# Expert tiles placed part by part, norm and routing moved off VectorE, and unit products taken out, in a top-k attention and mixture-of-experts block

## The diff under test

The common list of slots goes. Each engine has its own table, `PLACED`, of where the parts of a hidden tile ("up", "down", "linear", "tanh", "product", "weigh") and of the chunk work stand among its pieces. Fewer of them stand behind the last search step.

Moved from VectorE: the normalisation of three quarters of the input, the gate rows, the broadcast of c and the second modulation; for the chunks 0 to 2 the residual sum (now a unit-matrix product in front of the projection, x2 copied by ScalarE with its sum), the statistics (ScalarE's squares with a sum, GpSimd's scaling and power), the scaling, all of the routing but the largest logit, the two largest and their indices, and the final sum (a unit-matrix product, copied by ScalarE). The tail's routing stays on VectorE for the most part.

The hidden biases are now put into the bank by a bf16 product of the biases (in three bf16 parts) with a picking matrix, so that ScalarE copies all three thirds of a tile's bank in one instruction of 384 columns without a bias; the routing weights are split into three bf16 parts too and spread by a bf16 product. Buffers: WORK three deep instead of two, LEFT two instead of three, fe four deep, fu, ft and fh three.

All unit products of the chunks 0 to 2 and those in front of the score tiles 13 to 27 are left out.

```diff
--- before.py
+++ after.py
...
+LINEAR = 4
+HIDDEN = 3
+PARTS = 3
...
-SLOTS = FT + 3
-SLOTS_IN = {7: (0, 0, 0, 2), 8: (1, 1, 1, 1), 9: (1, 0, 0, 0), 10: (1, 1, 2, 1), 11: (1, 1, 1, 3), 12: (1, 2, 2, 1), 13: (1, 4, 0, 1), 14: (1, 0, 1, 4), 15: (2, 2, 0, 1)}
-SLOTS_LATE = (2, 1, 1, 0, 1, 0, 2)
-
-
-KEEP_BUSY = {('c', 0): 6, ('x', 0): 1, ('h', 0): 3, ('k', 0): 2, ('hidden', 2): 5, ('norm', 2): 8, ('hidden', 1): 4, ('hidden', 0): 4, ('hidden', 3): 3, ('out', 3): 2, ('norm', 3): 3, ('route', 0): 5, ('rows', 0): 3, ('route', 1): 3, ('rows', 1): 3, ('t', 0): 3, ('t1', 0): 2, ('t2', 0): 2, ('s3', 0): 1, ('s5', 0): 1, ('s9', 0): 2, ('s10', 0): 2, ('s11', 0): 2, ('scores', 13): 1, ('scores', 14): 1, ('scores', 15): 1, ('scores', 16): 1, ('scores', 17): 1, ('scores', 18): 1, ('scores', 19): 1, ('scores', 20): 1, ('scores', 21): 1, ('scores', 22): 1, ('scores', 23): 1, ('scores', 24): 1, ('scores', 25): 1, ('scores', 26): 1, ('scores', 27): 1}
-
-
-CHUNK_WORK = {(5, 2): (('project', 0),), (6, 0): (('root', 0),), (6, 3): (('norm', 0),), (7, 0): (('router', 0),), (9, 1): (('project', 1),), (9, 3): (('root', 1),), (10, 1): (('norm', 1),), (10, 3): (('router', 1),), (13, 1): (('project', 2),), (13, 2): (('root', 2),), (14, 0): (('norm', 2),), (14, 1): (('router', 2),), (15, 1): (('gather', 12), ('gather', 13)), (15, 3): (('gather', 14),)}
-
-BESIDE = {1: ((4, 'inputs', 0),), 6: ((22, 'norm', 0),), 7: ((4, 'scale', 0), (19, 'logits', 0), (30, 'route', 0)), 9: ((29, 'norm', 1),), 10: ((8, 'scale', 1),), 11: ((0, 'logits', 1), (17, 'route', 1)), 12: ((9, 'finish', 0),), 14: ((0, 'norm', 2), (9, 'scale', 2), (13, 'logits', 2), (16, 'route', 2), (29, 'finish', 1))}
-
-
-SLOTS_FIRST = ()
+
+
+KEEP_BUSY = {('c', 0): 6, ('x', 0): 1, ('h', 0): 3, ('k', 0): 2, ('out', 3): 2, ('norm', 3): 3, ('hidden', 3): 3, ('t', 0): 3, ('t1', 0): 2, ('t2', 0): 2, ('s3', 0): 1, ('s5', 0): 1, ('s9', 0): 2, ('s10', 0): 2, ('s11', 0): 2}
+
+
+
+
+PLACED = {
+    "PE": {
+        (3, 1): "bias", (5, 6): "project0", (5, 20): "norm0", (7, 1): "rows0", (7, 9): "up", (7, 15): "up", (8, 0): "up",
+        (8, 5): "up", (8, 15): "down", (8, 19): "down up down up down", (9, 5): "project1", (9, 9): "down up",
+        (9, 10): "norm1", (9, 15): "down", (10, 0): "down up", (10, 5): "up up rows1", (10, 19): "down up down up down",
+        (11, 5): "up up down", (11, 19): "down down up up", (12, 5): "down up up down", (12, 19): "down down up down up up",
+        (13, 2): "project2", (13, 5): "down", (13, 7): "norm2", (13, 19): "down rows2 down", (14, 2): "up up",
+        (14, 4): "gather12", (14, 5): "up up down", (14, 9): "down", (14, 15): "up up down up up down up up down up",
+        (15, 5): "gather13 down down up down up up", (15, 6): "down", (15, 15): "down up up down up down up down down",
+        (15, 18): "down", (15, 20): "gather14", (16, 1): "down down", (16, 7): "down",
+    },
+    "ACT": {
+        (2, 20): "bias", (5, 5): "project0 lift0", (5, 8): "square0", (5, 18): "norm0", (6, 0): "router0", (7, 0): "rows0",
+        (7, 9): "linear", (7, 20): "tanh linear", (8, 9): "tanh linear linear", (8, 13): "tanh tanh",
+        (8, 20): "linear linear tanh", (9, 1): "project1", (9, 4): "lift1", (9, 5): "square1", (9, 9): "tanh linear norm1",
+        (9, 10): "tanh", (9, 13): "router1", (9, 20): "linear", (10, 4): "rows1", (10, 9): "tanh linear",
+        (10, 13): "linear tanh tanh", (10, 20): "linear linear tanh tanh", (11, 9): "linear linear", (11, 13): "tanh tanh",
+        (11, 20): "finish0 linear linear tanh tanh", (12, 9): "linear linear", (12, 13): "tanh tanh linear",
+        (12, 20): "tanh linear linear project2", (13, 0): "lift2", (13, 1): "square2", (13, 5): "norm2", (13, 6): "tanh",
+        (13, 9): "tanh router2", (13, 15): "rows2", (13, 20): "linear linear tanh tanh",
+        (14, 10): "linear linear tanh tanh linear linear linear tanh linear tanh tanh linear",
+        (14, 16): "tanh finish1 linear linear tanh linear",
+        (15, 10): "tanh tanh tanh linear linear linear linear tanh tanh tanh linear", (15, 21): "tanh tanh linear",
+        (16, 3): "tanh",
+    },
+    "POOL": {
+        (1, 18): "zero1 zero2", (2, 18): "bias zero3", (3, 18): "gates", (4, 18): "attention",
+        (5, 21): "spread2 sel lift0 experts0 root0 experts1", (6, 16): "router0 spread3 pick0", (7, 16): "product",
+        (8, 16): "weigh product weigh product product weigh weigh",
+        (9, 16): "product product weigh lift1 root1 weigh product weigh router1",
+        (10, 16): "pick1 product weigh product product weigh weigh",
+        (11, 16): "product product weigh weigh product product weigh weigh",
+        (12, 16): "product product weigh weigh product product weigh weigh product",
+        (13, 16): "weigh product product lift2 root2 weigh router2 weigh pick2",
+        (14, 13): "product product weigh weigh product product weigh weigh product product product weigh weigh weigh product",
+        (15, 13): "weigh product product product weigh product weigh weigh weigh product product product weigh weigh weigh product product",
+        (16, 8): "weigh weigh product weigh",
+    },
+}
+
+BESIDE = {6: ((18, 'logits', 0), (31, 'route', 0)), 9: ((18, 'logits', 1), (26, 'route', 1)), 13: ((11, 'logits', 2), (16, 'route', 2))}
...
+def shares(H):
+
+    yield "probs", H
+    yield "left", H
+    if H % TILES:
+        yield "weighed", H - 1
...
+        for k in range(PAIR, TILES):
+            yield from shares(TILES * LAST + k)
+        yield "values", LAST
+        for what in ("project", "root", "norm", "router", "scores"):
+            yield what, FINAL
+        yield "finish", FINAL - 1
...
+def ordered(engine, st):
+
+    placed = PLACED[engine]
+    at = 0
+    for piece in pieces(st):
+        yield from named(placed.get((st, at), ""))
+        yield piece
+        at += 1
+    yield from named(placed.get((st, at), ""))
+
...
-        WORK = sb("WORK", [P, TURNS, TILES, N])
+        WORK = sb("WORK", [P, DEEP, TILES, N])
         SHIFT = sb("SHIFT", [P, DEEP, TILES, N])
-        LEFT = sb("LEFT", [P, DEEP, TILES, N], BF16)
+        LEFT = sb("LEFT", [P, TURNS, TILES, N], BF16)
...
+            pool.tensor_scalar(nmean1[:, 1:NQ], meanvar1[:, 1:NQ, 0], -1.0, 1.0, ALU.mult, ALU.mult).then_inc(s["nmean1"], 1)
+            pool.wait_ge(s["nmean1"], 1)
+            pool.wait_ge(s["rstd1"], 2)
+            for q in range(1, NQ):
+                pool.tensor_scalar(xn1[:, q, :], xin[:, q, :], nmean1[:, q:q + 1], rstd1[:, q:q + 1], ALU.add, ALU.mult)\
+                    .then_inc(s["ln1"], 1)
...
+            def split_scores(c):
+
+                pool.tensor_copy(rparts[:, 0, :], score[:, :]).then_inc(s["split"], 1)
+                pool.wait_ge(s["split"], SPLIT * c + 1)
+                pool.tensor_tensor(rlow[:, :], score[:, :], rparts[:, 0, :], ALU.subtract).then_inc(s["split"], 1)
+                pool.wait_ge(s["split"], SPLIT * c + 2)
+                pool.tensor_copy(rparts[:, 1, :], rlow[:, :]).then_inc(s["split"], 1)
+                pool.wait_ge(s["split"], SPLIT * c + 3)
+                pool.tensor_tensor(rparts[:, 2, :], rlow[:, :], rparts[:, 1, :], ALU.subtract).then_inc(s["split"], 1)
+
+            def last_scores():
+
+                pool.wait_ge(s["rexp_done"], NC_)
+                pool.wait_ge(s["inverse"], 1)
+                pool.tensor_scalar(score[:, :], rexp[:, :], rinv[:, :], 1.0, ALU.mult, ALU.mult).then_inc(s["last_score"], 1)
+                pool.wait_ge(s["last_score"], 1)
+                split_scores(FINAL)
+
+            def zero(block):
...
+            def minus_mean(c):
+
+                pool.wait_ge(s["lifted"], c + 1)
+                pool.tensor_scalar(nmean2[:, :], sum2[:, :], -1.0 / D, 1.0, ALU.mult, ALU.mult).then_inc(s["ln2"], 1)
+
+            def scale_2(c):
+
+                pool.wait_ge(s["squared"], c + 1)
+                pool.tensor_scalar(var2[:, :], ssq2[:, :], 1.0 / D, EPS, ALU.mult, ALU.add).then_inc(s["ln2"], 1)
+                pool.wait_ge(s["ln2"], 3 * c + 2)
+                pool.tensor_tensor(rstd2[:, :], var2[:, :], minus_half[:, 0:1], ALU.pow).then_inc(s["ln2"], 1)
+                pool.wait_ge(s["ln2"], 3 * c + 3)
+                pool.tensor_scalar(xn2[:, :], x2[:, c, :], nmean2[:, :], rstd2[:, :], ALU.add, ALU.mult).then_inc(s["xn2_done"], 1)
+
+            PICKS = 6
+
+            def biased_scores(c):
+
+                pool.wait_ge(s["rexp_done"], c + 1)
+                pool.tensor_tensor(rinv[:, :], rtotal[:, :], minus_one[:, 0:1], ALU.pow).then_inc(s["pick"], 1)
+                pool.wait_ge(s["pick"], PICKS * c + 1)
+                pool.tensor_scalar(score[:, :], rexp[:, :], rinv[:, :], 1.0, ALU.mult, ALU.mult).then_inc(s["pick"], 1)
+                pool.wait_ge(s["pick"], PICKS * c + 2)
+                pool.tensor_tensor(rbias[:, :], score[:, :], col("gb"), ALU.add).then_inc(s["route"], 1)
+                split_scores(c)
+
+            def pick(c):
+
```

(187 more changed lines are left out.)

349 lines of the change are left out of this document (143 added, 206 removed).

## The computation

```python
mod = (silu(c) @ wmod)                                  # sa, ca, ga, sb, cb, gb
h = layernorm(x) * (1 + ca) + sa
q, k, v = h @ Wq.T + bq, h @ Wk.T + bk, h @ Wv.T + bv   # 16 heads
scores = einsum('bhqd,bhkd->bhqk', q, k) / sqrt(8)      # causal mask
vals, idx = top_k(scores, 32)
attn = softmax(masked to the kept 32)
x = x + ga * ((attn @ v) @ Wo.T + bo)
h = layernorm(x) * (1 + cb) + sb
s = softmax(h @ gate_w.T); _, idx = top_k(s + gate_b, 2); rw = s at idx, 0 elsewhere
hid = silu((h @ w1 + b1) * (h @ w3 + b3))               # 8 experts and the shared one
x = x + gb * (sum_e rw[e] * (hid[e] @ w2[e] + b2[e]) + shared)
```

## The kernel as it stood

| | |
|---|---|
| time, median of 3 runs | 241.86 us (241.46 to 242.08) |
| the profiled execution's own time | 241.52 us |
| its span (slowest core) | 239.7 us |
| VectorE busy | 213.6 us (89%), 867 instructions |
| TensorE busy (products) | 206.1 us (86%), 1546 instructions |
| ScalarE busy | 157.1 us (66%), 515 instructions |
| GpSimd busy | 121.8 us (51%), 249 instructions |

### One profiled run, no edit

The page is one execution under the profiler, slowest core; times in us unless marked ns, Lnnn a source line. Parts: engine busy times, 40 slices in busy tenths (PEclk is TensorE's granted clock), DMA queues, the critical chain, the costliest instruction groups (busy, mean ns, idle before and its releaser), DMA issues. The chain is left out here.

```text
span 239.7 us, 5368 instructions; the slowest of 8 cores (237.2 to 239.7 us)
## 1 busy us (share of the span) xinstructions
PE 206.1 (86%) x1546; PEld 179.2 (75%) x1546; DVE 213.6 (89%) x867; ACT 157.1 (66%) x515; POOL 121.8 (51%) x249
## 2 busy tenths in 40 slices
PE   6997999899299999989786988979776897697996
PEld 6986887687288888778575876877676897596895
DVE  3599799999999999999999999999999999902684
ACT  2446887758146996696775869966626577665471
POOL 4822999942303576342953375882502468638100
PEclk9999999999769999999999999999979799999999
DMA  5792000000000000000000000000000000000000
GB/s 103 171 270 114 1 1 4 0 0 5 0 0 3 1 0 4 0 0 3 1 0 3 3 14 0 1 0 3 1 0 3 11 1 4 0 0 4 0 11 14
DMA packets 3635, 4.53 MB, mean 19 GB/s; under 512 B 643, under 2 KB 3213, under 8 KB 3606
## 3 DMA queue, kind: packets, MB, share of 16 engines
q1 hardware_dynamic: 3174, 3.87, 5.8%
q10 hardware_dynamic: 432, 0.31, 0.8%
HBM read 3.92 MB, written 0.26 MB: 17 GB/s over the span
## 5 line engine op out<-in xcount | busy, mean ns | idle before, releaser
L553 DVE MATCH_REPLACE8 WORK<-TOPV,WORK 128x48 f32<-128x48 f32 (+29 forms) x180 | 76.4, 430 | 0.0
L546 DVE MAX8 TOPV<-WORK 128x8 f32<-128x48 f32 (+29 forms) x180 | 70.7, 434 | 0.0
L1052 PE MATMUL pO<-VX,PT 128*128 128x128 f32 x320 | 49.5, 287 | 0.5
L1010 PE MATMUL pS<-KT,QB 128*128 128x128 f32 (+24 forms) x116 | 41.5, 440 | 5.1 <-ACT S L781 3.8
L1052 PEld LDWEIGHTS pO<-VX,PT 128*128 128x128 f32 x320 | 41.3, 194 | 1.7 <-ACT PT L817 1.5
L453 POOL TENSOR_TENSOR rsum<-ORAW,minus_one 128x4 f32<-128x4 f32 x15 | 15.1, 1009 | 40.1 <-ACT ORAW L822 40.1
L473 POOL TENSOR_TENSOR fu<-fa,fc 128x128 f32<-128x128 f32 x39 | 17.8, 456 | 34.7 <-ACT fc L884 25.9
L817 ACT ACTIVATE PT<-pT 128x128 f32<-128x128 f32 (+3 forms) x64 | 28.0, 437 | 7.5 <-PE pT L1040 7.3
L781 ACT ACTIVATE S<-pS 128x80 f32<-128x80 f32 (+29 forms) x58 | 23.5, 405 | 13.8 <-PE pS L1011 13.7
L797 ACT ACTIVATE SHIFT<-S,NMAX 128x16 f32<-128x16 f32 (+31 forms) x64 | 29.5, 507 | 1.0
L1025 PE MATMUL pT<-w_ident,SHIFT 128*128 128x128 f32 x156 | 29.1, 289 | 0.0
(11 more groups left out here) (174 smaller groups left out, 431.8 us busy)
## 6 DMA issues: line engine op xcount, KB each, us to landing
w_w<-in_w SPq DMA_DIRECT2D x3, 832.0 KB
w_wmod_cols<-in_wmod_cols ACTq DMA_DIRECT2D x2, 128.0 KB, 4.2
xres<-in_x SPq DMA_DIRECT2D x4, 64.0 KB, 3.0
out<-osum SPq DMA_DIRECT2D x4, 64.0 KB, 1.6
xin<-in_x SPq DMA_DIRECT2D x1, 192.0 KB, 4.9
w_wmod_rows<-in_wmod_rows SPq DMA_DIRECT2D x1, 128.0 KB
xin<-in_x SPq DMA_DIRECT2D x1, 64.0 KB, 2.4
w_ident<-in_ident SPq DMA_DIRECT2D x1, 64.0 KB, 3.4
```

Of the source, the lines that this page charges most:

```text
L546: dve.max(TOPV[:, slot, k, 8 * r:8 * r + 8], source(st, k, r)).then_inc(s["search"], 1)
L553: dve.match_replace(out=WORK[:, st % TURNS, k, 0:n], in_to_replace=TOPV[:, slot, k, 8 * r:8 * r + 8], in_values=source(st, k, r), imm_valu ...
L1010: pe.matmul(bank[:, 0:wide], QB[:, j, :, :], KT[:, g, 0:wide], start=True, stop=False)
L1052: ins = pe.matmul(pO[:, VW * k:VW * k + VW], PT[:, H % 2, P * c:P * c + P], VX[:, c, k % NG, :], start=c == 0, stop=c == blocks - 1)
```

## On the chip

The edit saved 5.1% of the run time.

The changed kernel takes 229.43 us (median, 229.07 to 229.69) against 241.78 us (241.46 to 242.08) for the kernel before in the same comparison: 12.35 us less, a ratio of 0.9488, 95% interval 0.9470 to 0.9507. The profiled execution took 229.36 us. Seven of its cores have spans of 224.2 to 225.2 us, the eighth, core 3, has 227.6 us (before: 237.2 to 239.7 us).

The account below looks back on a forecast made before the run. The prediction took VectorE to bound the top-32 search that fills about 30 to 210 us. Its terms summed as 241.9 - 8.6 - 3 + 1 = 231.3 us, forecast as 231 us, between 226 and 239.

Parts of the forecast that it names:

- 8.6 us from VectorE: In the top-32 search: about 48 small instructions leave VectorE, 11.5 us together, less 48 x 0.06 us already hidden.
- 3 us behind the search: Between search and last products, a 7.68 us stretch with four expert slots: leaving three down products there saves 3 us.
- 1 us back for new waits: GpSimd and ScalarE take over the small work; their longer chain should hide, costing perhaps 1 us in new waits.
- 0.06 us of overlap: In the search: neighbouring independent VectorE instructions overlap (0.67 us replacement followed 0.60 us later), hiding some 0.06 us of each.
- an instruction taken from VectorE inside the search should shorten the span almost by its own time: Search, about 30 to 210 us: VectorE, busy 20.00 of 20 us in two stretches, bounds it; removals shorten the span.
- the prediction's way to the other side: Late search: without unit products TensorE gets low clock some 30 us, scores late, about 18 us lost, 249 us; slower 0.09.

## Review

### Why the time fell by 12.35 us, and where the prediction stood

The prediction was 231.3 us (8.6 us from VectorE, 3 us behind the search, 1 us back for new waits), range 226 to 239; the kernel took 229.43 us. Two of the gains came nearly as reckoned, one was not foreseen, and one step was wrong in the early part of the search; the last two about cancel, so that the time came closer than the reckoning deserved.

**The main cause: VectorE sets the pace of the search, and 48 small instructions left it.** With instructions of the same kinds put back at the same places on scratch data, and their true work left on the other engines, the kernel took 236.62 us, 7.2 us more (5.8 to 7.2 us by single executions); the length of the search went from 187.4 to 194.7 us on core 1. These 7.2 us are 58% of the 12.35, and rather too much than too little, as the instructions put back recorded 1 to 2 us more than the 11.5 us of those taken out. The prediction took each of the 48 at its recorded time less 0.06 us of overlap. For steps 6 to 14 that was right: the 38 put back there recorded 9.3 us on core 1, which makes 7.0 us less the overlap, and lengthened these steps by 6.8 us. The same reckoning gives 8.4 - 2.3 = 6.1 us for the 38 taken out, and these steps became 6.8 us shorter on core 1, 0.4 us of it as two of VectorE's waits there went too. The Trainium skill says in "VectorE: DVE Perf Modes", in the section on the TRN2 errata, that instructions from SBUF pay a fixed cost each, whatever their size. The trace agrees: a result of 128x1 took 0.142 us where one of 128x128 took 0.27 to 0.40 us, so a chain of tiny steps is dear on the engine that sets the pace.

**The step that was wrong: "an instruction taken from VectorE inside the search should shorten the span almost by its own time", in steps 1 to 3.** Ten of the 48 stood there, 3.1 us less 0.6 us of overlap. Putting them back cost 0.4 to 0.9 us of search, not 2.5. VectorE is not full there: the first scores have to come from TensorE through ScalarE, and without the small instructions it waits 2.0 to 2.3 us for them, with them 0.3 to 0.7 us. The prediction took its evidence from 50 to 70 us and used it for the stretch from 12 to 35 us as well.

**The term that was missing: the third WORK buffer.** In the kernel before, VectorE waited 1.39 us at 28 us for ScalarE to have read WORK. The prediction did not list that wait. With WORK two deep and LEFT three deep again the same 1.39 us came back in step 3, and the kernel took 231.21 us, 1.8 us more, of which the trace gives 1.4 to 1.5 us to that step on most cores. It about made up for what steps 1 to 3 failed to give: that the forecast was only 1.9 us off is in part luck.

**Behind the search.** The prediction counted 3 us for four slots that no longer stand in front of the last products. With four up and seven down products of chunk 2 and what goes with them behind the search, as before the change, where the changed kernel has three down products, it took 232.69 us, 3.3 us more; the wait for the last products went from 3.9 to between 6.3 and 7.4 us. The traces give the stretch behind the search 5.1 us in all; the 1.3 us beyond that wait were not in the prediction. They lie behind the last router product (14.4 us from it to the last sum before, 13.1 us after), on a chain that is TensorE's for the most part before. Two things are shorter on it: 0.8 us of chunk 2's last products that stood right behind the router product, and the gate products, 13 passes of bf16 now and 26 of float32 before. Putting the tile parts back returned 0.3 us of the 1.3; how the other 1.0 us is shared was tried in no run.

**Sum.** 7.2 + 3.3 + 1.8 = 12.3 us by single runs; with all three undone at once 240.80 us, a ratio of 0.9976 (0.9945 to 1.0007) to the kernel before. On the slowest core this near meeting hides about 2 us that stayed gained (steps 1 to 3 and the stretch behind the search) and 1.1 us of new length in steps 6 to 14. So a fourth cause of some 2 us, such as the cheaper gate products, is not excluded, and a larger one is.

**The low clock, the prediction's way to the other side, did not come where it was feared.** The prediction saw some 30 us of low clock in the late search, with scores late and about 18 us lost. From 150 to 190 us the granted clock stayed at 1.00, with TensorE busy 17.70 and 17.92 us of each 20. It was low from 194.8 to 201.6 us, but the last score product had ended at 156.6 us, so that this stretch could make no score late. The 18 us did not follow from the row either: 18.24 of 20 us of work, doubled over 30 us, would be some 25 us too long. What a short low stretch does to the search while scores are still made is seen from 123.8 to 127.2 us. Core 0 had the low clock there and core 4 the full one:

```profile
123.80:127.20 3.40, 3.40 (x18) 3.17 (x17) 3.40 (x12) 1.74 (x6) 3.16 (x9) 0.50 0.09 24
```

```profile
123.80:127.20 3.40, 2.88 (x26) 2.44 (x23) 3.40 (x11) 1.92 (x5) 3.23 (x9) 1.00 0.06 16
```

VectorE was busy 3.40 of 3.40 us on both, and steps 6 to 12 took the same on both within 0.1 us. The longest such stretch in any trace, from 22.7 to 32.9 us on core 5 of the kernel with the small instructions put back, lengthened step 3 from 6.96 to 7.12 us. That scores made two steps ahead cover it is the likely reason; a stretch of 30 us was seen in no run.

The low clock mattered once: on the slowest core in the profile, after two microseconds with TensorE busy 1.10 of 2 us, the clock was at 0.51, nearly all at the 1.2 GHz level:

```profile
46.00:48.00 2.00, 1.10 (x7) 0.75 (x8) 2.00 (x12) 1.19 (x5) 1.84 (x4) 1.00 0.00 0
48.00:50.00 2.00, 2.00 (x11) 2.00 (x11) 2.00 (x11) 0.00 (x0) 2.00 (x2) 0.51 0.00 0
```

Just there stand the transposes of chunk 0's outputs, 3.55 us on this core against 2.05 us on core 5 at the full clock. Everything up to the chunk's router logits hangs on them, and the largest logit is the one thing of the chunk that VectorE still waits for in step 6:

```profile
57.69 0.17 DVE L784 TENSOR_REDUCE rneg<-M 128x1 f32<-128x8 f32 x1 [1.01 <-PE M L1243]
```

Step 6 took 11.37 us on this core and 10.25 to 10.27 us on the seven others. It is 1.1 us, on one core; the prediction had set 1 us aside for new waits. The rest by which this core is last is its start: its first match-replace came at 14.3 us, that of the others at 12.1 to 13.1 us. With unit products put back in front of the score tiles 13 to 27 the kernel took 229.30 us and had the same wait on five cores, so they are no cure for it. In these two profiles the six cores that had the low clock between 45 and 52 us are the six that waited 1.0 to 1.3 us, and the ten others did not wait. The rival reading, that relief of TensorE was part of the gain, falls for these fifteen unit products: 229.30 against 229.43 us. The 35 around norm, routing and hidden tiles were not tried by themselves.

**What made room for the earlier places.** When the kernel before got its seven late slots in the last search step, whole and in the common order, it took 252.53 us, 10.8 us more, and the wait for the last products rose to 17 to 19 us. There chunk 2's routing weights were copied out at 186.1 us, so that its thirteen tiles had 22 us from the first tile to the end of the search, and at GpSimd's pace of 1.84 us a tile they need 24. Up to then GpSimd had little to do: it was busy 4.64 of the 20 us from 170 to 190 us in the kernel before. In the changed kernel the weights are there at 158.7 us, the tiles have 31.6 us, GpSimd is busy 15.45 us between 170 and 190 us, and little is left for the end. That points to the earlier routing as the condition. Earlier routing and the separate placing of parts were not run apart, so their shares stay open.

### What to carry to other kernels

Where one engine is full for most of the span, count its small instructions, take each at its duration less the overlap that the timeline shows, and check stage by stage that the engine really has no wait there: relief in a stage that is fed late turns into a wait. Moving work forward from a tail pays only if every engine of its chain can take it at that place: count from the moment its inputs are there, at the pace of the slowest engine of the chain, and if it does not fit, bring the inputs forward first.

### What the runs showed of the hardware

GpSimd was not evenly slower than VectorE at the moved work. The scaling of 128x128 took 0.444 us against 0.398 us (0.332 us in norm 2). A power of a 128x1 column took 0.557 us where VectorE's reciprocal took 0.157 us, and the comparison with a multiplication over 128x256 1.110 us against 0.274 us. These two lines are of GpSimd in the changed kernel:

```profile
L508 POOL TENSOR_SCALAR g_sign<-rows 128x256 f32<-128x256 f32 x1 | 1.1, 1110 | 0.0
...
L502 POOL TENSOR_SCALAR xn<-xin,nmean,rstd 128x128 f32<-128x128 f32 x3 | 1.3, 444 | 0.1
```

The Trainium skill states in "GPSIMD Engine Reference", section "Key points", that VectorE is about twice as fast for elementwise work; here the ratio lay between 1.1 and 4, by the operation, and the measurement decides. GpSimd's 18.5 us more of work did not slow VectorE's max and match-replace instructions: step 15 kept its length to 0.01 us. Some of VectorE's small instructions were longer beside products of GpSimd. In the run with the small instructions put back, one with a 128x8 result took 0.22 us with GpSimd idle and 0.67 us beside GpSimd's product with 128x256 results, and three others took 0.38 to 0.49 us beside such products and 0.21 to 0.22 us without. Copies and reciprocals of one column kept their 0.14 to 0.16 us beside GpSimd. The kernel before has a case too: VectorE's routing weights of 128x8 took 0.51 us beside such a product, and 0.22 to 0.23 us otherwise.
